# Attention scores of two heads at once on two 64-row groups of TensorE, from unstacked queries and keys

## The diff under test

The queries and keys of all four pairs stay where the projection leaves them: head a = 0 of a pair on partitions 0 to 63, head a = 1 on 64 to 127, HI and LO side by side in `QK`. The tile `nat`, the stacking transfers and their semaphores are gone. `scores(b, j)` now computes both tiles of step pair j in one go: for each half of the columns, four products of 64 rows for each head, the two heads alternating, each into its own half of `SC`. It is issued once per two steps, after the transposes of the odd tile, and waits for the exponentials of both earlier tiles. The fillers of two steps are issued together after an odd step.

```diff
+SCORE_PRODUCTS = ((HI, HI), (LO, HI), (HI, LO), (LO, LO))
-        nat = sb("nat", [P, 2, 2, HALF], F16)
-        QK = sb("QK", [P, 3, 3, 2, T], F16)
-        QS, KH, KL = QK[:, 0], QK[:, 1], QK[:, 2]
+        QK = sb("QK", [P, PAIRS, 2, 2, T], F16)
+        def qk_part(part, pair, n):
+            return QK[:, pair, n // 2, part, (n % 2) * HALF:(n % 2 + 1) * HALF]
...
-            def stack_qk(F, b, pair, n):
...
-            def scores(b, i):
-                pair, t, a = tile_of(b, i)
-                if i % 4 == 0:
-                    for half in range(2):
-                        pe.wait_ge(stacked[half], (b * PAIRS + pair + 1) * PAIR_STACKED)
-                wait(pe, e_done, b * STEPS + i - 1)
+            def scores(b, j):
+                pair, t, _ = tile_of(b, 2 * j)
+                if j % 2 == 0:
+                    pe.wait_ge(filler_out, QKV_BEFORE[NUMBER["qk", b, pair, 3]] + 1)
+                wait(pe, e_done, b * STEPS + 2 * j)
                 for half in range(2):
                     cols = slice(half * HALF, half * HALF + HALF)
-                    for K, start in ((KH, True), (KL, False)):
-                        last = nc.tensor.matmul(SC[:, i % 2, cols], QS[:, STACK[pair], a, t * P:(t + 1) * P],
-                                                K[:, STACK[pair], a, cols], start=start, stop=not start)
-                last.then_inc(s_done, 1)
+                    for n, (pq, pk) in enumerate(SCORE_PRODUCTS):
+                        for a in range(2):
+                            rows = slice(a * D, a * D + D)
+                            last = nc.tensor.matmul(SC[:, a, cols], QK[rows, pair, 0, pq, t * P:(t + 1) * P],
+                                                    QK[rows, pair, 1, pk, cols], start=(n == 0), stop=(n == 3))
+                            if half == 1 and n == 3:
+                                last.then_inc(s_done, 1)
...
             scores(0, 0)
+            item, lo, hi = portion(0, 0)
+            pe.wait_ge(y_done, NUMBER[item])
+            filler(item, lo, hi)
             for b in range(IMAGES):
                 for i in range(STEPS):
-                    if i + 1 < STEPS:
-                        scores(b, i + 1)
-                    elif b == 0:
+                    transposes(b, i)
+                    if i % 2 == 1 and i + 1 < STEPS:
+                        scores(b, i // 2 + 1)
+                    elif i % 2 == 1 and b == 0:
                         scores(1, 0)
-                    item, lo, hi = portion(b, i)
-                    ...
-                        filler(item, lo, hi)
-                    transposes(b, i)
...
                         weighted_sum(b, i - 1)
...
+                    for k in (i, i + 1) if i % 2 == 1 else ():
+                        item, lo, hi = portion(...)
+                        ...
+                            filler(item, lo, hi)
```

More of the change, by code:

```diff
@@ L41 @@
 FIRST_PAIR_TURNED = 9
-STACK = [0, 1, 0, 2]
 IMAGES = 2
@@ L259, in bass_groupnorm_attention_kernel @@
         stored = [sem(f"stored{c}") for c in range(8)]
-        stacked = [sem(f"stacked{c}") for c in range(2)]
         stat_in = sem("stat_in")
@@ L314, in __call__ @@
                 self.eng.wait_ge(self.sem, self.n)
-        Q_STACKED, K_STACKED = 4 * 16, 4 * 16
-        PAIR_STACKED = Q_STACKED + K_STACKED
+        def qk_part(part, pair, n):
+            return QK[:, pair, n // 2, part, (n % 2) * HALF:(n % 2 + 1) * HALF]
         @block.sync
@@ L369, in _ @@
                 sp.dma_start(xc[:, kc, :], xr_v[1, kc * P:(kc + 1) * P, :]).then_inc(xc_loaded[kc], 16)
-            sp.wait_ge(w_turned, FIRST_PAIR_TURNED)
             for F, (kind, b, i0, i1) in enumerate(FILLERS):
-                if F == NUMBER["qk", 0, 1, 0]:
-                    sp.wait_ge(w_turned, 12)
                 if F == NUMBER["qk", 0, 2, 0]:
+                    sp.wait_ge(filler_out, QKV_BEFORE[F])
                     for i in range(8):
                         load_residual(0, i)
-                if kind == "qk":
-                    stack_qk(F, b, i0, i1)
-                elif kind == "proj":
+                if kind == "proj":
                     store(F, b, i0, i1)
@@ L542, in _ @@
                         weighted_sum(0, STEPS - 1)
+                    for k in (i, i + 1) if i % 2 == 1 else ():
+                        item, lo, hi = portion(b + k // STEPS, k % STEPS) if b * STEPS + k < IMAGES * STEPS else (None, 0, 0)
+                        if item:
+                            if lo == 0:
+                                pe.wait_ge(y_done, NUMBER[item])
+                                if item[0] == "proj":
+                                    pe.wait_ge(at_done, 16 if item[1] == 0 else 16 + 12)
+                            filler(item, lo, hi)
                     if i % 4 == 1 and (b, i) != (0, 1):
@@ L651, in filler_hi @@
                 else:
-                    half = i1 % 2
-                    hi = nat[:, half, HI, :]
-                    wait(act, stacked[half], (b * PAIRS + i0) * PAIR_STACKED + (Q_STACKED if i1 >= 2 else 0))
+                    hi = qk_part(HI, i0, i1)
+                    wait(act, s_done, (b * PAIRS + i0 - 3) * 16)
                 nc.scalar.activation(hi, scaled_result(NUMBER[item]), ACT.Copy).then_inc(yh_done, 1)
@@ L979, in filler_lo @@
                 hi, lo = ((V[:, b, HI, i0, :], V[:, b, LO, i0, :]) if kind == "v" else
-                          (nat[:, i1 % 2, HI, :], nat[:, i1 % 2, LO, :]))
+                          (qk_part(HI, i0, i1), qk_part(LO, i0, i1)))
                 pool.wait_ge(yh_done, QKV_BEFORE[NUMBER[item]] + 1)
```

## The program it belongs to

```python
xn = group_norm(x, 32 groups) * gn_w + gn_b              # 512 x 1024
q, k, v = split(reshape(qkv_w @ xn + qkv_b, (8 heads, 3 * 64, 1024)))
weight = softmax(einsum('bct,bcs->bts', q * scale, k * scale))   # 1024 x 1024 per head
a = einsum('bts,bcs->bct', weight, v)
out = x + proj_w @ a + proj_b
```

## Where the time went without the edit

| quantity | value |
|---|---|
| time, median of 3 runs | 578.66 us (578.47 to 578.76) |
| profiled execution, span of the slowest core | 578.6 us |
| PE busy, PEld busy | 528.3 us (91%), 361.5 us (62%) |
| DVE, ACT, POOL busy | 456.6 us (79%), 379.1 us (66%), 137.9 us (24%) |
| granted PE clock, mean of the core | 0.944; 0.81 from 108 to 200 us, 1.00 from 250 to 560 us |
| PE busy from 120 to 560 us | all of it |
| exponentials | 128 of 1207 ns; one before 108 us, one after 560 us |
| row maximum L832, its scaled negative L833 | 1222 ns, 214 ns each, 128 of each |
| LO part of the probabilities L921, HI part L690 | 684 ns, 595 ns each, two of each per tile |
| scaling of a filler's result L826 | 802 ns |
| stacking transfers QK<-nat | 128, 2.0 to 2.4 us from issue to landing |

### Profiler output for the unedited kernel

How to read it: one execution, slowest core, us unless ns; L and a number is a source line. 1 busy time by engine, 2 the same in 40 slices (tenths; PEclk the granted TensorE clock), 3 DMA queues, 4 the chain that set the end, 5 groups by cost and what they waited for, 6 DMA issues and landing times. The chain is left out here.

```text
span 578.6 us, 13375 instructions; the slowest of 8 cores (575.2 to 578.6 us)
## 1 busy us (share of the span) xinstructions
PE 528.3 (91%) x5514; PEld 361.5 (62%) x5514; DVE 456.6 (79%) x737; ACT 379.1 (66%) x698; POOL 137.9 (24%) x182
## 2 busy tenths in 40 slices
PE   0039969899999999999999999999999999999997
PEld 0023534567776677777776677777777777777763
DVE  1498836777788878888888888888888888888872
ACT  2547343588867768777777777777677766666660
POOL 1275263010113424132131231212121311111000
PEclk9999868888888889999999999999999999999999
DMA  7933004001500210300011100130211221212112
GB/s 179 213 117 109 2 0 106 22 20 37 184 19 19 59 35 20 74 2 1 1 30 47 37 2 19 25 70 20 57 42 34 52 78 56 63 50 74 39 37 75
DMA packets 24766, 30.77 MB, mean 53 GB/s; under 512 B 4992, under 2 KB 17280, under 8 KB 24704
## 3 DMA queue, kind: packets, MB, share of 16 engines
q1 hardware_dynamic: 22544, 29.90, 19.6%
q10 hardware_dynamic: 2160, 0.01, 0.3%
HBM read 13.12 MB, written 4.19 MB: 30 GB/s over the span
## 5 line engine op out<-in xcount | busy, mean ns | idle before, releaser
L690 ACT ACTIVATE PT<-TP 128x512 f16<-128x512 f32 x256 | 139.9, 595 | 124.5 <-PE TP L455 124.4
L921 DVE SCALAR_TENSOR_TENSOR PT<-TP,PT 128x512 f16<-128x512 f32 x256 | 164.5, 684 | 44.3 <-ACT PT L690 43.7
L832 DVE TENSOR_REDUCE nmax<-SC 128x1 f32<-128x1024 f32 x128 | 156.4, 1222 | 20.6 <-PE SC L444 16.8
L613 ACT ACTIVATE Pr<-SC,nbias,sscale 128x1024 f32<-128x1024 f32 x128 | 154.5, 1207 | 2.2 <-DVE nbias L833 2.2
L455 PEld LDWEIGHTS TP<-id,Pr 128*128 128x128 f32 x1024 | 124.2, 144 | 28.0 <-issue 4.0
L455 PE MATMUL TP<-id,Pr 128*128 128x128 f32 x1024 | 138.1, 280 | 0.8 <-ACT Pr L613 0.8
L444 PE MATMUL SC<-QK 128*128 128x512 f16 x512 | 137.1, 393 | 1.7 <-DMA QK<-nat 1.7
L474 PE MATMUL AV<-V,PT 128*128 128x64 f16 x3072 | 113.2, 195 | 0.9 <-DVE PT L921 0.9
L474 PEld LDWEIGHTS AV<-V,PT 128*128 128x128 f16 x3072 | 109.8, 99 | 2.7 <-DVE PT L921 1.0
L423 PE MATMUL FB<-XN,Wqkv 128*128 128x512 f16 x360 | 99.4, 407 | 5.2 <-DVE yf L823 4.8
L983 POOL TENSOR_TENSOR nat<-yf,nat 128x512 f16<-128x512 f32 x30 | 34.8, 1160 | 221.3 <-ACT nat L656 221.3
(11 more groups left out here) (100 smaller groups left out, 387.2 us busy)
## 6 DMA issues: line engine op xcount, KB each, us to landing
QK<-nat SPq DMA_DIRECT2D x64, 128.0 KB, 2.4
xc<-in_x_dram SPq DMA_DIRECT2D x8, 512.0 KB, 6.1
QK<-nat SPq DMA_DIRECT2D x64, 64.0 KB, 2.0
xres<-in_x_dram SPq DMA_DIRECT2D x16, 256.0 KB, 3.0
out_dram<-xres SPq DMA_DIRECT2D x16, 256.0 KB, 2.0
QK<-in_L_conv_qkv_w_dram SPq DMA_DIRECT2D x6, 512.0 KB, 18.5
PT<-in_L_conv_proj_w_dram SPq DMA_DIRECT2D x1, 1024.0 KB, 20.9
V<-in_L_conv_gn_w_dram SPq DMA_DIRECT2D x1, 256.0 KB, 10.7
```

The lines of the kernel that those rows point to most:

```text
L613: nc.scalar.activation(Pr[:, i % 2], SC[:, i % 2, :], ACT.Exp, bias=nbias[:, i % 4:i % 4 + 1], scale=sscale[:, 0:1], accum_out=acc[:, (i / ...
L690: nc.scalar.activation(PT[:, i % 2, HI, c], TP[:, c], ACT.Copy, scale=PS) \
L832: chain(v.tensor_reduce(nmax[:, q:q + 1], SC[:, i % 2, :], AX.X, ALU.max, negate=True))
L921: v.scalar_tensor_tensor(PT[:, i % 2, LO, c], TP[:, c], PS, PT[:, i % 2, HI, c], ALU.mult, ALU.subtract).then_inc(pl_done, 1)
```

## Timing with the edit

The kernel now needs 24.4% more time.

The changed kernel took 719.98 us, median of 4 runs (718.81 to 720.25), beside 578.71 us for the kernel before on the same chip: 1.2435 times the time, 95% interval 1.241 to 1.2459, slower by 141 us. One of the four runs of the kernel before, of 616.78 us, was a slow one, and the ratio goes by the fast runs alone. The profiled execution spans 717.1 us on its slowest core.

What follows compares the result with a forecast made beforehand. The prediction took a chain from scores through both exponentials, once per two tiles, as the bound: 8.7 us plus 0.6 for fillers, 9.3 against 7.2, 2.1 us times 64 is 134 us, so 578.7 becomes 712 us, range 670 to 760.

Steps and rivals of the forecast that it cites:

- PE was the bound before: Tile loop of the kernel before: PE busy without a gap, 3.6 us per tile on average, 7.2 us for two.
- The chain's length: Once per two tiles in the changed loop, transposes, scores, maximum and exponentials in sequence were to take 8.7 us.
- The two terms of 1.40: In the loop, each of the two exponentials with its accumulator read was put at 1.40 us per two tiles.
- The fillers: Filler scaling (0.80 us) between maxima and LO parts, and 12 filler matmuls before transposes, were to add 0.6 us on average.
- DVE's work fits in just under the chain: In the changed loop, DVE's work per two tiles was to fit in just under the 8.7 us sum.
- The sum: Over the loop, 9.3 us against 7.2 us for two tiles, 2.1 us times 64, was to add 134 us.
- The row groups: In the score matmuls, two 64-row groups streaming side by side were to add no PE time: eight slots for two tiles.
- The prediction's 1.92 us for this step: Eight score slots to the row maximum: 1.07 us for four slots, 0.85 more, together 1.92 us.
- The stacking transfers: The 128 stacking transfers that the change takes away were said to bound nothing.
- That the row groups would not overlap: In the score matmuls, each pair would cost 1.7 us more, time near 820 us; no separate chance given.
- That the exponentials and maxima would hide behind fillers and weighted sums: In the loop, PE would stay the bound and shorter weight loads show: about 573 us; faster had chance 0.04.

## Review

### Why the prediction was right: the bound moved from TensorE to a chain that the shared refill of SC creates

The main cause: the scores of two tiles are now issued together and only after both earlier exponentials have read SC, so the way scores, maximum, exponential, transposes, exponential, transposes is gone through in the open once per two tiles. One such round is called a period here, and the bare period is a round that no filler holds up. With that order alone, put into the kernel before with its 128-row matmuls and its stacking transfers kept, the kernel took 705.39 us against 580.44 us, 125 us of the 141 us of the whole change.

- **PE was the bound before.** The prediction held that PE was full in the loop. Right: with 8 of 24 weighted-sum matmuls per tile taken out, the kernel before fell from 580.4 to 551.4 us, which is all that they took of PE (0.23 us per tile), and PE still had no gap from 250 to 520 us. The same cut in the changed kernel is worth 8.5 us.
- **The chain's length.** The prediction summed six steps from the rows of the kernel before to 8.7 us. The changed kernel's bare period is 8.84 us. By steps, forecast and measured: transposes to scores 0.87 and 1.03, scores to maximum 1.92 and 1.93, maximum to exponential 1.50 and 1.51, exponential to transposes 1.40 and 1.35, transposes to the next exponential 1.61 and 1.67, exponential to transposes 1.40 and 1.35. The two terms of 1.40 were not read off: from the exponential's start to the end of its accumulator read the trace before has 1.30 us.
- **The fillers.** It added 0.6 us on average for fillers. The mean over the loop is 9.34 us, 0.5 above the bare period, so the size came out well, but partly by luck. At granted clock 1.00, behind 255 us, the excess is 0.38 us. The rest comes from the start of the loop, where the granted clock was 0.81 and the shortest period 9.5 us, for which the prediction had no term. The mechanism was half right. It saw 12 filler matmuls ahead of the even tile's transposes, and 8 of the 46 periods behind 255 us are longer by that (9.11 to 9.35 us). It saw DVE's scaling of a filler as a delay to DVE's other work. What 16 periods show instead is PE itself waiting 0.79 to 0.92 us between two fillers, for DVE to empty FB, the one PSUM bank that takes their results, with the even tile's transposes behind in PE's order. Those 16 hold 14.6 of the 18 us of excess.
- **DVE.** It said that DVE's work fits in just under the chain. There was more room than that: from 400 to 560 us of the changed kernel DVE is busy for 102.6 of 160 us.
- **The sum.** 9.3 less 7.2 us over 64 pairs was to give 134 us and 712 us in all. The means over the loop are 9.34 and 7.14 us. From first to last maximum the loop went from 453.4 to 591.7 us, 138 us more; the time came to 720 us.
- **The row groups.** It took them to stream side by side at no extra PE time. Sixteen 64-row matmuls take 1.90 us, eight 128-row ones 1.89. The Trainium skill, TensorEngine Tiling (Array Packing), section Key Properties, says that different tiles of the array can execute loads and matmuls in parallel; the 1.90 us agrees. But it is not quite free here, and the step that put it at nothing missed. Between the transposes and the first 64-row matmul lie 1.03 us against 0.93 for a 128-row one, and from the scores to the weighted sum behind them 1.83 us against 1.73. So a pair costs PE 0.20 us more. The same section of the Trainium skill, in TensorEngine Tiling (Array Packing), states that a change of tiling mode drains TensorE; the 0.10 us on either side fits that, and no run separates it from other causes.
- **The end of the even tile.** Since both heads end together, the even tile's maximum starts 0.21 us later than with 128-row matmuls that finish the even tile first. When both tiles were signalled on the last matmul in the 128-row kernel, scores to maximum rose from 1.71 to 1.92 us. The prediction's 1.92 us for this step already held that delay. Behind 255 us the mean period is 8.96 us with the order alone, 9.07 with the late signal and 9.22 in the changed kernel. By these means, times 63 periods, an estimate of the late signal is 7 us, and of the 64-row matmuls 10 us. Together that is about the 16 of the 141 us that the order alone does not give (1.2435 less 1.215 times).
- **The stacking transfers.** They bounded nothing in the loop, as forecast: in the kernel before, the scores waited 1.7 us for them in all, at the start of the loop.
- **The rivals.** That the row groups would not overlap, for some 820 us, did not come: it would have needed 1.7 us more per pair. That the exponentials and maxima would hide behind fillers and weighted sums, for 573 us, failed too. In the bare period PE waits 0.36 us for the even tile's exponential and 1.23 us for the odd tile's, as it has nothing left to do ahead of those transposes; its waits for exponentials are 82.6 us in all. Nor did the weight loads give anything back: the 64-row ones take 94 ns (median) where the 128-row ones took 98, but there are twice as many, 45.8 us in all against 44.8.

```profile
L444 PEld LDWEIGHTS SC<-QK x512: 95/98/204, 102.1 to 556.2; 128*128 128x128 f16 x171
L418 PEld LDWEIGHTS SC<-QK x1024: 92/94/148, 97.7 to 687.5; 64*128 64x128 f16 x171
```

These are the weight loads of the scores, before and after (min/median/max ns, first and last start).

What stays open: how much of the moved fillers alone is in the 125 us. The joint scores and the grouping of the fillers were always changed together; only the bare period, which late fillers don't touch, tells something: 8.51 us with the order alone against 6.97 us on average before is 1.54 us, or 99 us over 64 pairs, so most of it is the shared refill. The fillers can be put at about 28 us at most, an estimate from the 0.45 us by which the mean period with the order alone (8.96 us) exceeds its bare one, times 63. The place of the scores behind the odd tile's transposes is a smaller part: with the scores issued ahead of them in the changed kernel it took 702.83 us, 19 us less than with the scores behind them and still 122 us above the 580.44 us before.

### What to carry to other kernels

Two PSUM halves that are filled and drained in turn are a buffer; filled in one go after both are drained, they are one buffer, and every latency from fill to drain is paid in the open. When operations are paired to fill an array better, first count whether PSUM still holds a second pair, and sum the chain over the engines from start-to-start times of the trace: here the sum of 8.7 us, against about 7.2 us per pair of PE-bound work, gave the direction and most of the size. A saving on transfers that nothing waited for is worth nothing against that.

### What the runs showed of the hardware

Of the two orders tried, the row groups overlapped in full only when they alternated. With the eight matmuls of one head issued ahead of the eight of the other, the sixteen took 2.78 us, where alternating took 1.90; the excess is 0.88 us, about four slots of 0.21 us, so by this estimate half of each head's matmuls still ran beside the other head's.

The granted clock of TensorE fell behind a short idle time at the loop's end. The stretches of the changed kernel there (busy us and count of PE, PEld, DVE, ACT and POOL, then the granted clock, the DMA share and GB/s):

```profile
696.70:700.00 3.30, 1.53 (x14) 0.56 (x10) 1.73 (x3) 0.22 (x1) 0.00 (x0) 1.00 0.03 13
700.90:704.60 3.70, 3.70 (x18) 1.40 (x15) 0.42 (x1) 0.00 (x0) 0.00 (x0) 0.54 0.01 2
704.60:710.00 5.40, 5.40 (x27) 2.60 (x26) 0.00 (x0) 0.47 (x1) 1.06 (x2) 1.00 0.01 3
```

and its timeline:

```profile
700.27 0.87 PE L449 MATMUL AV<-V,PT 128*128 128x64 f16 x24 [2.04 <-DVE PT L899]
...
700.98 5.74 PE L395 MATMUL SC<-XN,Wp 128*128 128x512 f16 x18
```

From 696.70 to 700.00 us PE was busy for 1.53 us, and it was idle for the 2.04 us just before the weighted sum; then the granted clock was 0.54 for a stretch, near the 1.2 GHz level, and back at 1.00 after it. The eighteen matmuls took 5.74 us; in the kernel before, behind 0.88 us of idle time, the same eighteen took:

```profile
563.55 0.88 PE L474 MATMUL AV<-V,PT 128*128 128x64 f16 x24 [0.88 <-DVE PT L921]
...
564.26 4.05 PE L423 MATMUL SC<-XN,Wp 128*128 128x512 f16 x18
```

That is 1.7 of the 3.6 us by which the part behind the loop grew. All five variants with the changed order have the same 2.04 us of idle time there. In four of them the clock fell too (0.54 to 0.59, the eighteen taking 5.54 to 5.74 us). With the two heads in turn it did not, and the eighteen took 4.05 us:

```profile
736.00:740.00 4.00, 4.00 (x28) 1.92 (x25) 0.42 (x1) 0.00 (x0) 0.00 (x0) 1.00 0.03 6
```

So the idle time alone does not decide it, and what does stays open. The gaps of 1.23 us that PE has in the periods of the loop left the granted clock at 1.00 behind 250 us.
